# Block numbers loaded as they stand, and a row loader two steps further ahead, in one pass of a graph network kernel

### What is the reference?

```python
h2 = jnp.concatenate([h, msg[rows_dom]], axis=-1) @ W_gconv + b_gconv
h2 = jax.nn.relu(_bn(h2, g2, be2))
agg = jax.ops.segment_sum(h2, rows_src, num_segments=n)
```

### Which lines change?

TensorE no longer reads packed words. At the head of four steps it loads 16 source block numbers (two loads of eight) and, while there are rows, 8 destination block numbers (one load) straight from the tables `tab` and `pairs`. VectorE's packing and the word table are gone. SyncE's half of the fetches is moved from 14 to 16 steps behind its row loads (`FETCH + AHEAD`), with the waits moved along, so that SyncE may bring rows two steps further ahead; ScalarE's half stays at 14.

```diff
-STEPS_D = (MT + LAG + 3) // 4 * 4
+AHEAD = 2
...
-        def block_of(word, at):
-            return nc.s_assert_within((word >> (5 * at)) & 31, 0, NB - 1, skip_runtime_bounds_check_because="fields of a word of blocks")
+        def blocks_of(eng, row, at, lag, size, i, most):
+            held, first = [], 4 * i - lag
+            for two in (first, first + 2):
+                if isinstance(two, int):
+                    low, high = max(two, 0), min(two + 2, most)
+                    got = list(load(eng, row, at + low * size, (high - low) * size, NB - 1)) if low < high else []
+                    held += [None] * (size * 2 - len(got)) + got if two < 0 else got + [None] * (size * 2 - len(got))
+                else:
+                    held += list(load(eng, row, at + two * size, 2 * size, NB - 1))
+            return [held[b * size:(b + 1) * size] for b in range(4)]
+        def dst_of(eng, i, lag):
+            held, first = [], 4 * i - lag
+            low, high = (max(first, 0), min(first + 4, MR)) if isinstance(first, int) else (first, None)
+            count = 4 if high is None else high - low
+            got = list(load(eng, pairs, low * 2, count * 2, NB - 1)) if count > 0 else []
...
-        def fetch_tiles(eng, half, i, b, rows, held):
+        def fetch_tiles(eng, half, i, b, rows, held, lag):
             if b == 0:
-                tile_rows(eng, half, i, held)
-            m, m4, _ = stage_of(i, b, FETCH, MT)
+                tile_rows(eng, half, i, held, lag)
+            m, m4, _ = stage_of(i, b, lag, MT)
             if m is not None:
                 wait_count(eng, S("d_sc"), m - 3)
-                x, x4, xi = stage_of(i, b, FETCH - 7, MR)
+                x, x4, xi = stage_of(i, b, lag - 7, MR)
...
-                fetch_tiles(sp, 0, i, b, rows, held)
+                fetch_tiles(sp, 0, i, b, rows, held, FETCH + AHEAD)
...
-            tile_steps(sp, rows_d, MT + FETCH)
+            tile_steps(sp, rows_d, MT + FETCH + AHEAD)
...
-            link(V.scalar_tensor_tensor(out=wt_tmp[0], in0=sb4[:, :, 3], scalar=32.0, in1=sb4[:, :, 2], op0=ALU.mult, op1=ALU.add))
...
-            link(V.tensor_tensor(dwords[:, 1:1 + MR], dwords[:, 1:1 + MR], high[:, 0:MR], ALU.bitwise_or))
...
-                fetch_tiles(act, 1, i, b, rows, held)
+                fetch_tiles(act, 1, i, b, rows, held, FETCH)
...
-                    held[0] = block_words(pe, i)
+                    if rows:
+                        held[1] = dst_of(pe, i, 1)
+                    held[0] = blocks_of(pe, tab, 2 * NT, LAG, H, i, MT)
...
-                        sb = block_of(held[0][b], k)
+                        sb = held[0][b][k]
...
-                    dbs = [block_of(held[0][b], H + k) for k in range(2)]
+                    dbs = held[1][b]
```

More of the change, by code:

```diff
@@ L251, in build @@
         srci = sb("srci", [P, RC * P], i32)
-        words = sb("words", [1, 4 * P + STEPS_D], i32)
+        words = sb("words", [1, 4 * P], i32)
         small = sb("small", [P, 1800])
@@ L341, in build @@
         tab = RW[D:D + 1, 0:3 * NT].bitcast(i32)
-        pairs, dwords = words[:, 0:4 * P], words[:, 4 * P:4 * P + STEPS_D]
-        wt_tmp = [WK[0:1, k * MT:(k + 1) * MT] for k in range(3)]
+        pairs = words[:, 0:4 * P]
         fill = F[:, 0:RC * P * 4].bitcast(i32)
@@ L457, in dst_blocks, with tile_rows @@
             return load(eng, pairs, n * 2, 2, NB - 1)
-        def block_words(eng, i):
-            return load(eng, dwords, i * 4, 4, 2 ** 30 - 1)
-        def block_of(word, at):
-            return nc.s_assert_within((word >> (5 * at)) & 31, 0, NB - 1, skip_runtime_bounds_check_because="fields of a word of blocks")
-        def tile_rows(eng, half, i, held):
-            first = 4 * i - FETCH
+        def blocks_of(eng, row, at, lag, size, i, most):
[13 more added lines that the diff above has]
+            got = list(load(eng, pairs, low * 2, count * 2, NB - 1)) if count > 0 else []
+            held = [None] * (8 - len(got)) + got if high is not None and first < 0 else got + [None] * (8 - len(got))
+            return [held[b * 2:(b + 1) * 2] for b in range(4)]
+        def tile_rows(eng, half, i, held, lag):
+            first = 4 * i - lag
             at, size = (first, 4) if not isinstance(first, int) else (max(first, 0), min(first + 4, MT) - max(first, 0))
@@ L1034, in _ @@
             dve.wait_ge(S("tab_in"), 48)
-            sb4 = tab[:, 2 * NT:3 * NT].rearrange("o (n k) -> o n k", k=H)
-            link(V.scalar_tensor_tensor(out=wt_tmp[0], in0=sb4[:, :, 3], scalar=32.0, in1=sb4[:, :, 2], op0=ALU.mult, op1=ALU.add))
[L1037 to L1044, removed]
-            link(V.tensor_tensor(dwords[:, 1:1 + MR], dwords[:, 1:1 + MR], high[:, 0:MR], ALU.bitwise_or))
             rt4 = tab[:, NT:2 * NT].rearrange("o (n k) -> o n k", k=H)
@@ L1942, in _ @@
             after(pe, "Rp")
-            held = [None]
+            held = [None, None]
             def round_d(i, b, rows):
                 if b == 0:
-                    held[0] = block_words(pe, i)
+                    if rows:
+                        held[1] = dst_of(pe, i, 1)
+                    held[0] = blocks_of(pe, tab, 2 * NT, LAG, H, i, MT)
                 n, s4, i4 = stage_of(i, b, 0, MR)
```

### What did one profiled run look like?

How to read it: one execution, slowest core, us unless ns; L and a number is a source line. 1 busy time by engine, 2 the same in 40 slices (tenths; PEclk the granted TensorE clock), 3 DMA queues, 4 the chain that set the end, 5 groups by cost and what they waited for, 6 DMA issues and landing times. The chain is left out here.

```text
span 5932.4 us, 124784 instructions
## 1 busy us (share of the span) xinstructions
PE 3690.5 (62%) x25719; PEld 2402.5 (40%) x25720; DVE 3771.8 (64%) x15337; ACT 978.9 (17%) x2602; POOL 2818.5 (48%) x3351
## 2 busy tenths in 40 slices
PE   3655555555555555559267777575777777567776
PEld 1434434334444444433145555423555544222222
DVE  8866666679999999946355555425666664433332
ACT  1000000011111111100022222203444430000000
POOL 0677777746666666617877777402333320000000
PEclk9999999975555555559577777697888875588878
DMA  1111111154444444448189898873666655276766
GB/s 39 33 33 29 33 29 33 38 131 118 117 118 118 118 117 117 116 57 298 46 238 259 258 259 256 190 295 105 194 190 190 193 159 120 71 282 277 312 247 249
DMA packets 900117, 902.10 MB, mean 152 GB/s; under 512 B 333618, under 2 KB 802546, under 8 KB 899697
## 3 DMA queue, kind: packets, MB, share of 16 engines
q1 hardware_dynamic: 589292, 684.66, 37.0%
q0 software_dynamic: 92464, 100.07, 8.5%
q10 hardware_dynamic: 218240, 115.91, 6.7%
HBM read 642.18 MB, written 257.97 MB: 152 GB/s over the span
## 5 line engine op out<-in xcount | busy, mean ns | idle before, releaser
L589 POOL DMA_INDIRECT F<-p_d,srci x832 | 830.3, 998 | 221.9 <-issue 191.0
L543 POOL DMA_INDIRECT slots<-small x782 | 808.5, 1034 | 231.6 <-issue 231.6
L580 POOL DMA_INDIRECT F<-y_d,NR x832 | 805.9, 969 | 222.3 <-issue 191.6
L1812 PE MATMUL ps<-WK,xb 128*128 128x512 bf16 (+3 forms) x2100 | 519.6, 375 | 116.4 <-DVE rest L1206 45.0
L1075 DVE SCALAR_TENSOR_TENSOR WK<-WK,ps 128x128 f32<-128x128 f32 x1407 | 482.4, 343 | 65.9 <-PE ps L1737 59.9
L1756 PE MATMUL ps<-WK 128*128 128x64 f32 x1664 | 408.3, 427 | 137.2 <-issue 103.7
L1680 PE MATMUL ps<-WK 25*128 25x25 f32 x1564 | 342.3, 384 | 236.3 <-DVE WK L893 236.3
L1737 PE MATMUL ps<-WK 128*128 128x128 bf16 x1407 | 185.8, 309 | 446.5 <-DVE WK L1080 446.5
L1966 PE MATMUL ps<-F,WK 128*128 128x64 bf16 x4224 | 406.7, 221 | 85.1 <-DVE WK L1057 37.8
L1680 PEld LDWEIGHTS ps<-WK 25*128 25x128 f32 x1564 | 336.8, 327 | 261.5 <-DVE WK L893 134.4
L1756 PEld LDWEIGHTS ps<-WK 128*128 128x128 f32 x1664 | 370.4, 328 | 159.5 <-issue 159.4
(11 more groups left out here) (385 smaller groups left out, 7650.2 us busy)
## 6 DMA issues: line engine op xcount, KB each, us to landing
WK<-A_sd SPq DMA_DIRECT2D x125, 832.0 KB, 7.8
WK<-A_sd SPq DMA_DIRECT2D x125, 768.0 KB, 7.7
WK<-dlrow_d SPq DMA_DIRECT2D x624, 128.0 KB, 3.2
A_sd<-WK SPq DMA_DIRECT2D x804, 64.0 KB
WK<-A_ds SPq DMA_DIRECT2D x50, 832.0 KB, 7.9
h_d<-WK ACTq DMA_DIRECT2D x208, 192.0 KB
WK<-h_d SPq DMA_DIRECT2D x208, 192.0 KB, 3.7
g_d<-WK POOLq DMA_DIRECT2D x208, 192.0 KB
```

Of the source, the lines that this page charges most:

```text
L543: nc.gpsimd.indirect_dma_start(out=slots, out_offset=bass.IndirectOffsetOnAxis(ap=idx[0:lanes, b, k:k + 1], axis=0), in_=rec[0:lanes, b, k ...
L580: nc.gpsimd.indirect_dma_start(out=l_y[:, n % 4, k, :], out_offset=None, in_=table, in_offset=bass.IndirectOffsetOnAxis(ap=yidx[:, n * H + ...
L589: nc.gpsimd.indirect_dma_start(out=pgr[:, n % 3, k, :], out_offset=None, in_=p_d, in_offset=bass.IndirectOffsetOnAxis(ap=srci[:, n * H + k ...
L1812: last = nc.tensor.matmul(ps[0:rows, c, 0:c_w], lhs, rows_in[:, j % 5, c_at - at:c_at - at + c_w], start=begin, stop=end)
```

### How long did it take before?

| | |
|---|---|
| time, median of 3 (5921.33 to 5926.1) | 5925.73 us |
| profiled execution, its own time | 5934.07 us |
| its span | 5932.4 us |
| d pass, first to last scatter matmul (L1966) | 4111.9 to 5096.3 us |
| TensorE busy, share of the span | 3690.5 us, 62% |
| VectorE busy, share of the span | 3771.8 us, 64% |
| mean granted TensorE clock | 0.759 |
| after one z: ScalarE copy (L1596), VectorE sums (L1339, L1343), each | 0.38, 0.42, 0.42 us |
| VectorE packs the words (L1036 to L1045) | 1289.4 to 1293.9 us |

### What happened to the run time?

The kernel needs nearly the same time, 0.33% more.

The kernel became slower, by a little: 5941.86 us (median of 11 runs) against 5922.31 us, a ratio of 1.0033 with a 95% interval of [1.0024, 1.0042]. 5870 us was forecast.

A forecast was written before the change was run, and what follows sets the result against it. The prediction took TensorE's wait for SyncE's h_d rows to bound steps with rows. From 5922.31 us, 77 off for the lead, 4 to 5 off for VectorE's packing, 15 back for loads and 10 for clock gave 5870 us, range 5825 to 5912.

The forecast's parts named there:

- The lead removes the wait for rows of h_d and takes 77 us off: Part with rows: SyncE two steps further ahead ends TensorE's wait for h_d; 3.77 to 3.4 us a step, 208 steps.
- The new loads cost 15 us, all in the part without rows: Turn heads without rows: TensorE's loads of eight numbers cost about 0.4 us in each of some 38 turns, 15 us.
- The price of one load: Register loads at the head of a turn: 527 ns for eight numbers, SyncE's median; 331 ns for TensorE's four.
- The field extractions, 1408 operations of 46 ns and partly covered: TensorE in the d pass: loses 1408 operations of 46 ns, part of them under matmuls; no separate total given.
- A denser TensorE gets less clock, 10 us: TensorE's granted clock may fall below the 0.88 of now when it is busier; 10 us taken as the cost.
- The strongest way to the other side: TensorE's loads exposed, step bound by the round through ScalarE: 141 loads cost 70 us, lead returns 30; 5965 us, slower 0.08.

### Why was the prediction wrong?

The main cause of the slowdown is the stop at the head of every four steps (a turn). TensorE's three loads of eight block numbers run one behind another there, and nothing covers them: 4.1 us in each of 52 turns with rows (147.2 us in 36 heads of one window), where one load of 331 ns stood before. The turn grew from 15.0 to 16.1 us, the part with rows from 768 to 822 us; the part without rows gave back 32.

**The lead removes the wait for rows of h_d and takes 77 us off: right by itself, and lost in this kernel.** With the lead alone, put into the kernel before, the time was 5846.7 us, 77 less than without it on the same chip. That the number came out to the microsecond is in part luck: it was forecast at the same clock, and TensorE's granted clock rose from 0.89 to 0.99. With the loads as they stand the lead is worth nothing that can be told: 5941.9 us with it, 5946.3 without. The stop at the head lets SyncE's rows arrive, so that without any lead TensorE's wait for h_d in 580 us had already fallen from 88.9 to 31.3 us. With the loads aligned and set apart, so that the stop is 0.75 us, the wait without the lead was back at 94.5 us and the lead worth 48 us. With a stop of 2.8 us, the loads aligned but together, the wait without the lead was 69.4 us, and taking it away gained nothing (5870.2 us with the lead, 5863.5 without): the stops and z's wait for VectorE grew by nearly as much.

**The new loads cost 15 us, all in the part without rows: the step that failed.** The prediction had both prices, 527 ns for a load of eight on SyncE and two loads more a turn. But it charged them only in the part without rows, where it saw TensorE wait for nothing but issue and itself, and put them at nothing in the steps with rows, without a reason. It was the other way round. In the part with rows the loads stop TensorE before the transposes, as nothing else is queued, 213 us in all (4.1 us x 52). That part grew by 54 us only, because the wait for h_d (88.9 us in 580 before) went and the scatters became shorter at the same time. In the part without rows the time fell from 263 to 231 us in spite of them. The reading of that part was not right either: from 4900 to 5096 us the TensorE of the kernel before waited 26 times for VectorE, 25.7 us in sum.

**The price of one load: missed by a factor of four.** The destination numbers of steps 4i-1 to 4i+2 begin 8 bytes short of a 32-byte border of their table, and that load took 2258 ns at the median; the other two took 762, from starts 16 bytes past such a border. With the table moved by 8 bytes the load took 797 ns and the kernel 5870.2 us: the place of one table was worth 72 us. That 5870 us is also the forecast is luck: in that kernel the lead gives nothing and three loads still stop every head for 2.85 us. The Trainium skill, "Runtime: NRT & Kernel Launch", section "Instruction fetch mechanics", has register loads at about 200 ns a register even in bulk; it speaks of loads from HBM, and these tables lie in SBUF. The slow load here is near that (2117 / 8 = 265 ns a number at the least), four aligned numbers in 331 ns are far below it.

**The field extractions, 1408 operations of 46 ns and partly covered: misread and too small.** Those 1408 make addresses, and they stayed. What left were 2464 shifts and masks of 36 ns on TensorE's own queue, ahead of the three matmuls of each block number. The twelve scatter matmuls of a tile took 1.22 us before and 0.65 us after, at the median from 4160 to 4740 us. One tile of the kernel before, then one of the kernel after, both at full granted clock:

```profile
4401.31 1.22 PE L1966 MATMUL ps<-F,WK 128*128 128x64 bf16 x12
```

```profile
4401.85 0.65 PE L1969 MATMUL ps<-F,WK 128*128 128x64 bf16 x12 [0.19 <-DVE WK L1058]
```

That made the 32 us without rows; with the lead alone that part stayed at 266 us. In the part with rows less of it shows: the three steps of a turn that have no head in them took 10.6 us in sum before, 9.5 with the lead alone and 8.9 in the change, so most of their shortening comes without touching the extractions. The bound had moved: z waits 65.4 us for VectorE's sum in that window of the change, 49.8 with the lead alone and 12.1 before.

**A denser TensorE gets less clock, 10 us: wrong way in the part with rows.** With the lead alone TensorE was busy 80% of a window and its granted clock there 0.99; in the change, 61% busy in a 200 us stretch, it was 0.82. A stop of 4.0 us with no work was followed by 5.1 us at 0.50 (1.2 of 2.4 GHz), and then 0.99. So that stop cost a second time, in slower matmuls behind it (the last matmuls of z 0.36 instead of 0.25 us). From 4160 to 4740 us the granted clock was 0.82 with stops of 4.1 us, 0.85 with 2.85 us and 0.95 with 0.75 us. How much of the 54 us that is was not measured apart.

**The strongest way to the other side** was nearly the mechanism: loads exposed, and a lead that gives back little. It put 70 us on the loads, at 0.5 us each, and let the lead give back 30: 5965 us, with a chance of 0.08 for slower.

With the three loads aligned and set apart, and the lead kept, the kernel took 5805.9 us where the kernel before took 5937.4 us on the same chip, a ratio of 0.9781; the lead alone had 0.9865, the same loads without the lead 0.9862. So each part of the change is worth having, and what made the whole slower is where and how the loads were placed.

### What carries over to other kernels?

Price a register load at the spot where it stands. Here three of them ran one behind another in the engine's queue: ahead of the first instruction of a turn nearly all of their time was a stop (3.8 us of loads, 4.1 us of stop), ahead of a wait that the engine had anyway most of it was covered (a stop of 0.75 us). Look at the start address of a load of several numbers, and read its duration in the queue's own lines. Before two gains are added, ask whether one of them makes the wait that the other removes, or fills it.

### What did the runs show of the hardware?

- A load of eight numbers from SBUF into TensorE's registers took 2117 to 2589 ns from a start 8 bytes short of a 32-byte border of its table, 760 to 1192 ns with the table moved onto the border, and 592 to 1242 ns from a start 16 bytes past one; four numbers took 328 to 338 ns. Why the first is slow stays open. The Trainium skill, "DMA: Bandwidth & Descriptors", section "Latency and other measured facts", has about 600 ns as the floor of such a load; 328 ns lies below it.
- Seven shifts and masks of 32 to 36 ns more on the queue, spread over the four groups of three matmuls of a tile, nearly doubled the time of the twelve matmuls (1.22 against 0.65 us): these small operations cost more than their own durations (7 x 36 ns = 0.25 us).
- TensorE's granted clock was 0.50 for 5.1 us behind an idle stop of 4.0 us, and 0.99 through a window in which it was busy 80% without such stops.
